# A routed FFN's expert tiles: rows transposed on the way in by the DMA in place of TensorE transposes and a PSUM copy

## The edit

Each tile's 128 words per row are fetched by a transposing DMA straight into 15 slots of the transposed form that the matmuls read. The two remaining words of each row (gate and destination) are fetched by a second DMA. The four transposes on TensorE, the copy on ScalarE and their semaphores are gone. The multiplication by the gate waits for the second DMA.

```diff
-        tin = ctw[:, 0:W * 2 * ROW].rearrange("p (s h r) -> p s h r", s=W, h=2)
-        txT = hidw[:, 0:R * S].bitcast(F16).rearrange("p (s l n) -> p s l n", s=R, l=2)
+        txT = ctw[:, 0:W * S].bitcast(F16).rearrange("p (s l n) -> p s l n", s=W, l=2)
+        tmeta = ctw[:, W * S:W * S + W * 4].rearrange("p (s h r) -> p s h r", s=W, h=2)
@@ SyncE
                         sp.wait_ge(t_out[c], 32 * i)
-                    sp.dma_start(tin[:, c, :, :], sorted_d[bass.ds(row[c], S), :].rearrange("(h p) r -> p h r", p=P)
-                                 ).then_inc(t_in[c], 16)
+                    sp.dma_start_transpose(txT[:, c, :, :], sorted_d[bass.ds(row[c], S), 0:C].bitcast(F16)
+                                           ).then_inc(tx_in[c], 16)
+                    sp.dma_start(tmeta[:, c, :, :], sorted_d[bass.ds(row[c], S), P:ROW].rearrange(
+                        "(h p) r -> p h r", p=P)).then_inc(tm_in[c], 16)
@@ TensorE
-                def turnx(i, c):
-                    t = W * i + c
-                    pe.wait_ge(t_in[c % W], 16 * (i + c // W + 1))
-                    if not (isinstance(i, int) and t == 0):
-                        pe.wait_ge(tx_done, t)
-                    for l in range(2):
-                        for h in range(2):
-                            ins = nc.tensor.transpose(p_tx[:, 0, l * S + h * P:l * S + (h + 1) * P],
-                                                      tin[:, c % W, h, l * (C // 2):(l + 1) * (C // 2)].bitcast(F16),
-                                                      identh[:, :])
-                    ins.then_inc(txp_done, 1)
                 def up(i, c, k, e, first):
                     if k == 0:
-                        pe.wait_ge(tx_done, t + 1)
+                        pe.wait_ge(tx_in[c], 16 * (i + 1))
-                    xh, xl = txT[:, c % R, 0, :], txT[:, c % R, 1, :]
+                    xh, xl = txT[:, c, 0, :], txT[:, c, 1, :]
                 def body(i, c, expert, first, last):
-                    if first and c == 0:
-                        turnx(i, 0)
-                        turnx(i, 1)
-                    if not (last and c + 2 >= W):
-                        turnx(i, c + 2)
@@ ScalarE
-                def outx(i, c, first):
-                    t = W * i + c
-                    act.wait_ge(txp_done, t + 1)
-                    if not (first and c < R):
-                        act.wait_ge(ta_done, KR * (t - R) + KR)
-                    nc.scalar.activation(txT[:, c % R, :, :], p_tx[:, 0, 0:2 * S].rearrange("p (l n) -> p l n", l=2),
-                                         ACT.Copy).then_inc(tx_done, 1)
-                        if k == 1 and not (last and c + 2 >= W):
-                            outx(i, c + 2, first)
@@ VectorE
                     dve.wait_ge(typ_done, t + 1)
+                    dve.wait_ge(tm_in[c % W], 16 * (i + c // W + 1))
-                                            tin[:, c % W, :, P:P + 1].to_broadcast([P, 2, C]), ALU.mult).then_inc(ty_done, 1)
+                                            tmeta[:, c % W, :, 0:1].to_broadcast([P, 2, C]), ALU.mult).then_inc(ty_done, 1)
@@ GpSimd
-                            out=y_d, out_offset=bass.IndirectOffsetOnAxis(ap=tin[:, c, h, P + 1:P + 2].bitcast(U32), axis=0),
+                            out=y_d, out_offset=bass.IndirectOffsetOnAxis(ap=tmeta[:, c, h, 1:2].bitcast(U32), axis=0),
```

More of the change, by code:

```diff
@@ L182, in xattn_ffn_kernel @@
         p_ta = [p_g, p_a, p_rt]
-        p_tx = p_xT
         p_ty = p_y
@@ L252, in xattn_ffn_kernel @@
         padded = sem("padded")
-        t_in = [sem(f"t_in{k}") for k in range(W)]
+        tx_in = [sem(f"tx_in{k}") for k in range(W)]
+        tm_in = [sem(f"tm_in{k}") for k in range(W)]
         t_out = [sem(f"t_out{k}") for k in range(W)]
-        txp_done = sem("txp_done")
-        tx_done = sem("tx_done")
         tg_done = sem("tg_done")
@@ L1395, in body @@
                     t, e = W * i + c, expert[c]
-                    if first and c == 0:
-                        outx(i, 0, first)
-                        outx(i, 1, first)
                     for k in range(KR):
```

## What the kernel has to compute

```python
logits = (xf @ Wr + br) / TAU
top_val, top_idx = jax.lax.top_k(logits, 2)
top_w = jax.nn.softmax(top_val, axis=-1)
onehot = jax.nn.one_hot(top_idx, E, dtype=x.dtype)
w = jnp.einsum('nke,nk->ne', onehot, top_w)
h = jnp.einsum('nd,edh->enh', xf, We1) + be1[:, None, :]
act = _geglu(h)                                   # a * gelu(g)
yE = jnp.einsum('enh,ehd->end', act, We2) + be2[:, None, :]
yr = jnp.einsum('end,ne->nd', yE, w)
return (ys + yr).reshape(B, T, Dm)                # ys: shared FFN
```

## Where the time went without the edit

| what | value |
|---|---|
| median of 3 runs | 618.19 us (615.72 to 619.23) |
| the profiled execution's own time | 618.51 us |
| its span in the trace | 616.8 us |
| PE busy (matmul) | 449.9 us, 73% of the span |
| DVE busy | 423.8 us, 69% |
| ACT busy | 356.7 us, 58% |
| POOL busy | 335.2 us, 54% |
| first and last transpose of the expert stage start at | 301.7 us and 557.8 us |

### Profiler output for the unedited kernel

The page is one execution under the profiler, slowest core; times in us unless marked ns, Lnnn a source line. Parts: engine busy times, 40 slices in busy tenths (PEclk is TensorE's granted clock), DMA queues, the critical chain, the costliest instruction groups (busy, mean ns, idle before and its releaser), DMA issues. The chain is left out here.

```text
span 616.8 us, 16885 instructions
## 1 busy us (share of the span) xinstructions
PE 449.9 (73%) x5114; PEld 371.6 (60%) x5115; DVE 423.8 (69%) x1106; ACT 356.7 (58%) x647; POOL 335.2 (54%) x322
## 2 busy tenths in 40 slices
PE   5688416565545878886599999999998999998000
PEld 2277315464323545563489899978877988997000
DVE  3679985577867576745378778877766777876092
ACT  3473556645166675633278777867766777785000
POOL 4522303777774677770046766666764766666100
PEclk9898757657679899997699999999999999999555
DMA  8940310222121454429333323222221222110299
GB/s 221 255 105 2 88 34 19 89 83 87 49 86 48 143 163 133 134 70 188 81 83 80 82 70 83 78 73 77 68 78 52 73 80 65 55 42 14 90 426 300
DMA packets 74907, 62.39 MB, mean 101 GB/s; under 512 B 7635, under 2 KB 68017, under 8 KB 73808
## 3 DMA queue, kind: packets, MB, share of 16 engines
q1 hardware_dynamic: 65936, 44.51, 26.5%
q0 software_dynamic: 8896, 16.94, 8.5%
HBM read 34.37 MB, written 24.28 MB: 95 GB/s over the span
## 5 line engine op out<-in xcount | busy, mean ns | idle before, releaser
L1464 POOL DMA_INDIRECT expert_out<-dens,ct x150 | 175.0, 1167 | 120.2 <-issue 75.5
L469 POOL DMA_INDIRECT sorted_rows<-rows,slot x128 | 129.5, 1012 | 69.5 <-issue 47.5
L1445 DVE SCALAR_TENSOR_TENSOR ex<-p_ga,vup,xn 128x256 f32<-128x256 f32 x150 | 72.0, 480 | 35.5 <-ACT xn L1405 23.7
L1351 PE MATMUL p_cy<-region,rows 128*128 x450 | 87.2, 221 | 0.0
L1350 PE MATMUL p_cy<-region,rows 128*128 x450 | 85.7, 220 | 2.0 <-DVE dens L1424 2.0
L1352 PE MATMUL p_cy<-region,rows 128*128 x450 | 86.6, 219 | 0.0
L1434 DVE SCALAR_TENSOR_TENSOR rows<-ex,rows 128x768 f16<-128x768 f32 x75 | 71.8, 957 | 13.0 <-ACT rows L1391 11.0
L1381 ACT ACTIVATE hid<-p_xT 128x512 f16<-128x512 f16 x75 | 44.8, 597 | 45.9 <-PE p_xT L1317 45.9
L1405 ACT ACTIVATE xn<-p_nd,vcol 128x256 f32<-128x256 f32 x150 | 69.8, 465 | 2.5 <-PE p_nd L1335 2.5
L1391 ACT ACTIVATE rows<-ex 128x768 f16<-128x768 f32 x75 | 63.2, 843 | 4.4 <-DVE ex L1445 1.8
L1123 PE MATMUL p_xT<-identh,rows 128*128 128x128 f16 x128 | 14.5, 283 | 53.7 <-DVE rows L819 48.9
(11 more groups left out here) (242 smaller groups left out, 1254.4 us busy)
## 6 DMA issues: line engine op xcount, KB each, us to landing
ct<-sorted_rows SPq DMA_DIRECT2D x75, 130.0 KB, 2.3
region<-expert_out SPq DMA_DIRECT2D x8, 1024.0 KB, 11.9
wst<-in_L_ffn_We_dram SPq DMA_DIRECT2D x12, 384.0 KB, 4.3
ct<-in_ctx_dram SPq DMA_DIRECT2D x8, 512.0 KB, 5.8
acc<-in_x_dram SPq DMA_DIRECT2D x8, 512.0 KB, 7.4
rows<-rows SPq DMA_DIRECT2D x8, 512.0 KB, 3.8
out_dram<-acc SPq DMA_DIRECT2D x8, 512.0 KB, 6.1
expert_out<-dens,ct POOLq DMA_INDIRECT x150
```

The source lines that it names most:

```text
L469: pool.indirect_dma_start(out=sorted_d, out_offset=bass.IndirectOffsetOnAxis(ap=slot[:, k, j, m:m + 1], axis=0), in_=rows[:, k, j, m, :], ...
L1351: nc.tensor.matmul(to, hh, wl, start=False, stop=False)
L1445: nc.vector.scalar_tensor_tensor(thid[:, c % R, k, :], p_ta[k][:, 0:S], vup[:, bass.ds(e * (2 * KR) + k, 1)], tgl[:, k, :], ALU.add, ALU.m ...
L1464: pool.indirect_dma_start(out=y_d, out_offset=bass.IndirectOffsetOnAxis(ap=tin[:, c, h, P + 1:P + 2].bitcast(U32), axis=0), in_=tyo[:, c % ...
```

## Timing with the edit

The edit saved 1.0% of the run time.

The changed kernel takes 611.01 us (610.9 to 611.79, 4 runs) against 617.92 us (615.72 to 619.23, 4 runs): ratio 0.9895, 95% interval 0.9865 to 0.9925. It is 6.9 us faster, where the forecast was 15 us (618.2 to 603 us). The profiled execution took 611.79 us, its span is 610.0 us.

The account below looks back on a forecast made before the run. TensorE was taken to bound the expert stage, busy 59.60 of 60 us. From 618.2 us, 17 us of transposes came off and 2 us for new short waits went back on: 603 us, range 596 to 640 us.

Parts of the forecast that it names:

- 75 x 0.23 = 17 us, all of it on the path while TensorE never waits: Expert stage: taking four transposes of 0.23 us per tile out of TensorE's queue gains their full time, 17 us.
- new short waits: Expert stage: GpSimd (2.9 us a tile) and VectorE (2.6) fit about 3.1 us with little slack; 2 us off the gain.
- under 3.1 us: Loads in the expert stage: condition that a tile's transposing transfer, with the small DMA behind it, costs the queue less.
- The feared slow transposing DMA: Expert-stage loads: transposing far below plain rate, queue sets the pace; kernel 638 us at 3.6 us a tile, some 710 at 4.6.

## Review

### Why the prediction was wrong

**The direction was right.** The prediction said that TensorE bounds the expert stage and that taking work out of its queue makes the kernel faster. In the changed kernel TensorE was busy 59.45 of 60 us in mid-stage, and the kernel took 611.01 us against 617.92, ratio 0.9895 (0.9865 to 0.9925). It forecast 603 us and a range of 596 to 640, which holds the result; the gain was 6.9 us and not 15.

**The step that failed** was "75 x 0.23 = 17 us, all of it on the path while TensorE never waits". The term itself was sized well: the transposes took 16.56 us of TensorE's queue, from start to start. That all of it is gained was wrong. The prediction read the busy share as time that the array needs, and counted only what the other engines might make it wait for (2 us). It put nothing for TensorE's own sequencer, the part of the engine that reads the program and hands instructions to the array. A tile's down-products run as two halves of ten equal matmuls. In the first half the weights' addresses depend on the expert's number, and the sequencer has 7 register operations of 46 ns among the matmuls and their weight loads. It takes 0.8 us from the first operation to the last, and the array needs 0.56 us.

**The main cause of the measured gain being less than half**: the sequencer, and not the array, sets the pace of that half, and the transposes filled time in which it could run ahead. The sum over the expert stage: 16.56 us of transposes gone, 4.40 us more in the first half of the down-products, 3.69 us more between the start of a tile's last up-products and the next tile, 1.89 us more in the rest, so 6.58 us gained. Outside the hardware loop the sequencer was ahead in time before the change (first half 0.565 us) and late after it (0.649 us). In the loop it was late already before (0.765 us, 0.776 after). There a tile became 0.12 us shorter (3.555 to 3.431), not 0.23, and the four transposes put back alone cost 0.03 us. What shows the cause:

- With the register operations of the down-products alone taken out (one expert's weights there), the changed kernel took 595.78 us, 15.2 us less, and its stage 237.20 us in place of 251.57. Of these 14.4 us, 9.9 came from the first half and 4.4 from the gap ahead of the next tile, so most of that gap is the sequencer's too.
- With one expert's weights throughout in both kernels, which takes out the register operations of all products, the difference is 611.46 - 595.07 = 16.4 us in the time and 14.1 us in the stage: the forecast's 15 us holds once the sequencer does not bind.
- With the four transposes alone put back, the kernel took 617.43 us. 16.7 us of transposes made the stage 6.7 us longer; a tile in the loop grew by 0.03 us, one outside by 0.15.
- With the same single expert's weights read through registers, it stayed at 609.29 us, so it is not the weights.

**The deduction of 2 us for "new short waits"** of VectorE and GpSimd did not see how such a wait costs. Tiles outside the loop ran at 3.08 us with fixed weights, so the other engines do follow at 3.1 us, as the prediction reckoned. But the sequencer waits for a product of VectorE ahead of a tile's second slice of up-products. In the kernel before, that product ended 0.17 us into a steady tile; in the changed kernel 0.10 to 0.46 us. The tiles where it came later than 0.32 us took 3.25 us on average, those where it came within 0.27 us 3.11 us. With fixed weights it came at 0.40 us and cost nothing. So the hand-off takes lead from the sequencer, and the register operations turn that into time. That the hand-off is what takes the lead is read from the traces; no run changes it alone.

**The loads** behaved as assumed: "under 3.1 us" per tile was the condition, and a tile's two issues took 2.3 us of the queue. The feared slow transposing DMA did not come. With a plain DMA in its place the kernel took 608.64 us, ratio 0.9876 (0.9851 to 0.9902), not separable from 0.9895. The Trainium skill, page "Advanced Engine Details and Errata", section "X-Bar Transpose (TRN2)", says that transposing DMAs are as fast as regular ones. For the kernel's time the runs agree. For the DMA engines they do not quite: their share from 300 to 555 us was 0.38 with the transposing DMA and 0.32 with the plain one, both at 74 GB/s.

**What stays open.** One stretch of four tiles between two rounds (tile 43 to 47) took 18.05 us before and 19.80 after. The windows there, before and then after (us, busy time and records of PE, PEld, DVE, ACT and POOL, granted clock, DMA share, GB/s):

```profile
455.00:465.00 10.00, 7.52 (x86) 5.99 (x84) 3.65 (x8) 5.69 (x12) 4.90 (x5) 1.00 0.29 79
455.00:465.00 10.00, 6.96 (x66) 5.60 (x64) 4.21 (x8) 3.73 (x7) 3.20 (x4) 0.83 0.26 48
```

The granted clock was 1.00 throughout before, the 2.4 GHz level. After, it was 0.83 on average: 0.50, the 1.2 GHz level, from 462 to 465 us, after TensorE had sat idle for 2.62 us. With the plain DMA the clock stayed at 1.00 and the stretch took 18.37 us; in the five other kernels it fell too, and the stretch took 19.2 to 20.4 us. So some 1.4 to 1.8 us of the missing gain is this stretch, 1.2 of it in the 3.69 us above. Why TensorE sat idle longer there was not followed, and each figure is from one profiled execution. It leaves the main cause as it is: the plain-DMA kernel, without that fall, gained 258.15 - 250.38 = 7.8 us in the stage.

### What to carry to other kernels

An engine that is 99% busy in the profile may still be waiting for its own sequencer, as TensorE was here. Compare the distance between starts of equal matmuls, in stretches with and without register-computed addresses, before pricing work that is taken out of its queue. Cheap work with static addresses next to a burst of short matmuls with computed ones can be partly free, and removing it then gives little: here 16.7 us of added transposes cost 6.7 us. The larger gain would lie in the addresses: 15 us, against 7 us for the transposes. That is a bound, as the kernels that reach it leave out the choice of the expert's weights.

### What the runs showed of the hardware

Matmuls of 128 columns with a register operation ahead of two of three ran at 0.25 us for three (366.51 to 366.76), against 0.16 to 0.17 us without. The operations themselves last 46 ns. At 128 columns and the full granted clock, ten matmuls took 0.56 us, so 56 ns each. The Trainium skill, page "TensorE: Matmul & The Clock Gate", section "Wait — 56ns, not 53.3ns?", gives 55 to 56 ns for this spacing; the trace agrees.

A transposing DMA of 128 KB held the issuing queue for 1.20 us (2.0 at most), a plain one of 128 KB for 0.37 us, one of 2 KB for 0.43 us. The first tile's up-products started 2.9 us after its transposing DMA was issued (300.22 to 303.12), where the plain load with transposes and copy had taken 4.0 us (299.46 to 303.47), one tile in one execution each.
